# Mixture-of-experts stage: row numbers converted two chunks ahead, the down projection one chunk later, two TensorE signals per chunk

### What does this kernel compute?

```python
xt = x.reshape(-1, D)                                   # 8192 x 128
topk_vals, topk_idx = jax.lax.top_k(xt @ router_w.T, 2)
g = jax.nn.sigmoid(topk_vals)
g = g / (g.sum(axis=-1, keepdims=True) + 1e-10)
for e in range(E):
    ge = jnp.sum(jnp.where(topk_idx == e, g, jnp.zeros_like(g)), axis=-1)
    h = jax.nn.silu(xt @ w_gate[e]) * (xt @ w_up[e])
    out = out + ge[:, None] * (h @ w_down[e])
...
x = _layernorm(x + ffn(x))
```

### Which lines change?

GpSimd converts the row numbers of chunk s + 2, no longer of s + 1, between the two indirect DMAs of chunk s and after them, and those of chunks 0 and 1 ahead of the loop; the last step's `deviation` goes ahead of the results of chunk 0. TensorE turns chunk s + 3 (before, s + 2) and makes the down projection of s - 2 (before, s - 1) behind the gate and up products of chunk s; `high`, `low` and `scale` (`LATE`) shift with it. The signals `gate_ps` and `up_ps` become one behind the up products, and those of `turn` and `down` one behind the down projection. `xin` has 11 buffers in place of 8.

```diff
--- before.py
+++ after.py
@@ -46,11 +46,11 @@
 FIRST = ((KNOWN + 1) * TOP * TOK - E * (HALF - 1) + HALF - 1) // HALF
 REST = SLOT_CHUNKS - FIRST
 AHEAD = 8
-XBUF = 8
+XBUF = 11
 HBUF = 4
 RBUF = 8
 WBUF = 3
-LATE = 2
+LATE = 3
 G = 4
 C = 4
 
@@ -183,7 +183,7 @@
         w_slot = sb("w_slot", [P, WBUF, 2, 2 * HID], F32R)
         x_hi, x_lo = sb("x_hi", [P, HBUF, HALF], F32R), sb("x_lo", [P, HBUF, HALF], F32R)
         xin = sb("xin", [P, XBUF, HT, ROW])
-        sb("to_blocks_1", [P, 992])
+        sb("to_blocks_1", [P, 212])
         h_sb = sb("h_sb", [P, HBUF, 2, HALF])
         scaled_sb = sb("scaled_sb", [P, RBUF, HT, DM])
         silu_sb = sb("silu_sb", [P, 2, 2 * HALF])
@@ -241,9 +241,9 @@
         tables, table_at, filled, made_tables = sem("tables"), sem("table_at"), sem("filled"), sem("made_tables")
         fill_made, tables_begun = sem("fill_made"), sem("tables_begun")
 
-        gate_ps, up_ps, silu_done, h_done = sem("gate_ps"), sem("up_ps"), sem("silu_done"), sem("h_done")
+        gate_up_ps, silu_done, h_done = sem("gate_up_ps"), sem("silu_done"), sem("h_done")
         addressed = sem("addressed")
-        y_ps, scaled, result_out = sem("y_ps"), sem("scaled"), [sem(f"result_out{n}") for n in range(RBUF)]
+        turn_down_ps, scaled, result_out = sem("turn_down_ps"), sem("scaled"), [sem(f"result_out{n}") for n in range(RBUF)]
         final_in = [sem(f"final_in{n}") for n in range(AHEAD)]
         sum_done, shift2_done = sem("sum_done"), sem("shift2_done")
         stats2_done, mv2_done, ve2_done, rstd2_done, y_done = (
@@ -563,8 +563,8 @@
                     for t in range(HT):
                         pool.indirect_dma_start(results, bass.IndirectOffsetOnAxis(ap=result_at[s % RBUF][:, t:t + 1], axis=0),
                                                 scaled_sb[:, s % RBUF, t, :], None).then_inc(result_out[s % RBUF], 16)
-                        if s + 1 < SLOT_CHUNKS:
-                            addresses(s + 1, t)
+                        if s + 2 < SLOT_CHUNKS:
+                            addresses(s + 2, t)
 
                 def behind(i, u):
 
@@ -645,12 +645,13 @@
                 pool.memset(member[:, :, :], 0.0).then_inc(constants, 1)
                 pool.wait_ge(constants, 1)
                 all_steps(pool, step)
-                for t in range(HT):
-                    addresses(0, t)
+                for s in range(2):
+                    for t in range(HT):
+                        addresses(s, t)
                 for s in range(SLOT_CHUNKS):
-                    results_out(s)
                     if s == 0:
                         deviation(STEPS - 1)
+                    results_out(s)
                     if s == 4:
                         powers(STEPS - 1)
                     if 14 <= s < 14 + 2 * TOP * TT and s % 2 == 0:
@@ -737,19 +738,22 @@
 
                 def weights_in(s, e):
 
-                    after(act, up_ps, s + 1 - WBUF)
+                    after(act, gate_up_ps, s + 1 - WBUF)
                     settle(act)
                     act.copy(w_slot[:, s % WBUF, :, :], wgu_sb[:, e, :, :]).then_inc(w_ready, 1)
 
                 def high(s):
 
-                    act.wait_ge(xt2_ps, s + 1)
-                    after(act, up_ps, s + 1 - HBUF)
+                    if s < 3:
+                        act.wait_ge(xt2_ps, s + 1)
+                    else:
+                        act.wait_ge(turn_down_ps, s - 2)
+                    after(act, gate_up_ps, s + 1 - HBUF)
                     settle(act)
                     act.copy(x_hi[:, s % HBUF, :], turned_ps(s)).then_inc(x_high, 1)
 
                 def silu(s):
-                    act.wait_ge(gate_ps, s + 1)
+                    act.wait_ge(gate_up_ps, s + 1)
                     after(act, h_done, s - 1)
                     act.activation(silu_sb[:, s % 2, :], (score_ps, scoret_ps)[s % 2][:, 0, :], ACT.Silu).then_inc(silu_done, 1)
 
@@ -783,8 +787,11 @@
                             act.wait_ge(tables, 2)
                         e = expert_of(s + 2)
                     silu(s)
+                    if s == 0:
+                        high(2)
+                    if s + 3 < SLOT_CHUNKS:
+                        high(s + 3)
                     if s + 2 < SLOT_CHUNKS:
-                        high(s + 2)
                         weights_in(s + 2, e)
                     if s == 5:
                         x1_copy(STEPS - 1, 1)
@@ -1065,21 +1072,22 @@
                 def low(s):
 
                     dve.wait_ge(x_high, s + 1)
-                    after(dve, up_ps, s + 1 - HBUF)
+                    after(dve, gate_up_ps, s + 1 - HBUF)
                     settle(dve)
                     dve.tensor_tensor(x_lo[:, s % HBUF, :], turned_ps(s), x_hi[:, s % HBUF, :].bitcast(F32),
                                       ALU.subtract).then_inc(x_low, 1)
 
                 def hidden(s):
                     dve.wait_ge(silu_done, s + 1)
-                    dve.wait_ge(up_ps, s + 1)
-
-                    after(dve, y_ps, s + 1 - HBUF)
+                    dve.wait_ge(gate_up_ps, s + 1)
+
+                    if s >= HBUF:
+                        dve.wait_ge(turn_down_ps, s - HBUF + 3)
                     dve.tensor_tensor(h_sb[:, s % HBUF, :, :].rearrange("p c t -> p (c t)"), silu_sb[:, s % 2, :],
                                       (score_ps, scoret_ps)[s % 2][:, 1, :], ALU.mult).then_inc(h_done, 1)
 
                 def scale(s):
-                    dve.wait_ge(y_ps, s + 1)
+                    dve.wait_ge(turn_down_ps, s + 3)
 
                     after(dve, result_out[s % RBUF], 16 * HT * (s // RBUF))
                     settle(dve)
@@ -1100,8 +1108,10 @@
                     if s >= LATE:
                         scale(s - LATE)
                     hidden(s)
-                    if s + 2 < SLOT_CHUNKS:
-                        low(s + 2)
+                    if s == 0:
+                        low(2)
+                    if s + 3 < SLOT_CHUNKS:
+                        low(s + 3)
                     if s == 1:
                         residual(STEPS - 1, 1)
                     if s == 4:
@@ -1352,7 +1362,7 @@
                             if there(i + 1):
                                 bias_t(i + 1, 0)
                         if u == NU and last:
-                            turn(0)
+                            turn(0).then_inc(xt2_ps, 1)
                         if first and u == 2:
                             pe.wait_ge(constants, 1)
                         if u >= 2:
@@ -1384,7 +1394,7 @@
                         pe.wait_ge(x_low, s - 1)
                     for q in range(HT):
                         last = pe.transpose(turned_ps(s)[:, q * P:(q + 1) * P], xin[:, s % XBUF, q, 0:DM], ident[:, :])
-                    last.then_inc(xt2_ps, 1)
+                    return last
 
                 def gate_up(s):
 
@@ -1392,14 +1402,14 @@
                     pe.wait_ge(x_low, s + 1)
                     pe.wait_ge(w_ready, s + 1)
                     b, w = s % HBUF, s % WBUF
-                    for n, signal in ((0, gate_ps), (1, up_ps)):
+                    for n in range(2):
                         for hh in range(2):
                             cols = slice(n * HID + hh * P, n * HID + hh * P + P)
                             out_ps = (score_ps, scoret_ps)[s % 2][:, n, hh * HALF:(hh + 1) * HALF]
                             pe.matmul(out_ps, w_slot[:, w, 0, cols], x_lo[:, b, :], start=True, stop=False)
                             pe.matmul(out_ps, w_slot[:, w, 1, cols], x_hi[:, b, :], start=False, stop=False)
                             last = pe.matmul(out_ps, w_slot[:, w, 0, cols], x_hi[:, b, :], start=False, stop=True)
-                        last.then_inc(signal, 1)
+                    last.then_inc(gate_up_ps, 1)
 
                 def down(s, e):
                     pe.wait_ge(h_done, s + 1)
@@ -1411,7 +1421,7 @@
                         for c in range(2):
                             last = pe.matmul(y[:, cols], h_sb[:, s % HBUF, c, cols], wd_sb[:, e, c, :],
                                              start=(c == 0), stop=(c == 1))
-                    last.then_inc(y_ps, 1)
+                    return last
 
                 for k in range(2):
                     turn_x(k, k)
@@ -1428,13 +1438,13 @@
                     scores(0, 0, v, (score_ps, scoret_ps)[v % 2])
                 turn_maxima(0, 0)
                 all_steps(pe, step)
-                turn(1)
+                turn(1).then_inc(xt2_ps, 1)
                 pe.wait_ge(tables, 1)
-                e_of = None
+                e_last, e_before, e_of = None, None, None
                 for s in range(SLOT_CHUNKS):
                     if s == FIRST:
                         pe.wait_ge(tables, 2)
-                    e_before, e_of = e_of, table_value(pe, expert_at, s, E - 1)
+                    e_last, e_before, e_of = e_before, e_of, table_value(pe, expert_at, s, E - 1)
                     gate_up(s)
```

(14 more changed lines are left out.)

### What did one profiled run look like?

One profiled execution on the slowest core, in us unless ns is written; L12 is line 12 of the kernel. 1 busy time (PEld: TensorE's weight loads), 2 busy tenths in 40 slices (PEclk: granted clock), 3 DMA queues, 4 the chain that ended last, 5 costly groups with the idle time before them and its releaser, 6 DMA issues. The chain is left out here.

```text
span 808.9 us, 33384 instructions
## 1 busy us (share of the span) xinstructions
PE 668.7 (83%) x13242; PEld 514.6 (64%) x13242; DVE 502.5 (62%) x1553; ACT 367.8 (45%) x546; POOL 462.6 (57%) x624
## 2 busy tenths in 40 slices
PE   4689999999999999999999987899676998889000
PEld 1356766666666666666666665889576997878000
DVE  6736677776766867767776683568333564545066
ACT  2134444344444434444434432656334675555048
POOL 6621255465465455556547354477766677677645
PEclk9889999999999999999999997899877899999555
DMA  6892643643644454464453203222323223222197
GB/s 158 236 282 79 172 124 110 172 136 104 163 138 138 128 168 121 127 184 122 121 164 124 78 24 86 80 81 80 87 86 116 71 84 87 79 80 67 43 346 277
DMA packets 83577, 103.54 MB, mean 128 GB/s; under 512 B 15488, under 2 KB 70144, under 8 KB 83424
## 3 DMA queue, kind: packets, MB, share of 16 engines
q1 hardware_dynamic: 73344, 82.26, 35.0%
q0 software_dynamic: 8640, 17.84, 6.8%
q10 hardware_dynamic: 1440, 1.31, 0.5%
HBM read 60.12 MB, written 40.79 MB: 125 GB/s over the span
## 5 line engine op out<-in xcount | busy, mean ns | idle before, releaser
L296 POOL DMA_INDIRECT slots<-rows_sb,slot_at x128 | 128.4, 1003 | 141.4 <-PE o_ps L1288 74.7
L815 DVE TENSOR_REDUCE neg_max<-score_ps 128x16 f32<-128x1024 f32 x109 | 133.2, 1222 | 81.2 <-PE score_ps L1232 79.6
L564 POOL DMA_INDIRECT results<-scaled_sb,result_at x142 | 139.3, 981 | 75.6 <-issue 54.6
L709 ACT ACTIVATE prob<-scoret_ps 128x1024 f32<-128x1024 f32 x109 | 111.8, 1025 | 144.1 <-PE scoret_ps L1232 140.7
L1288 PE MATMUL o_ps<-v_sb,prob 128*64 128x18 f32 x2048 | 74.3, 212 | 4.3 <-issue 4.2
L742 ACT CAST w_slot<-wgu_sb 128x1024 fp32r x71 | 74.7, 1053 | 0.1
L1288 PEld LDWEIGHTS o_ps<-v_sb,prob 128*64 128x64 f32 x2048 | 70.2, 141 | 4.9 <-issue 4.8
L1242 PE MATMUL score_ps<-bias_hl,fold 128*128 128x512 f16 x218 | 66.1, 385 | 2.5 <-DVE neg_max L815 2.5
L1302 PE MATMUL ctx_ps<-diag,o_sb 128*64 128x64 f32 x896 | 53.9, 236 | 16.9 <-DVE o_sb L830 10.6
L1248 PE MATMUL scoret_ps<-bias_hl,fold 128*128 128x512 f16 x218 | 66.3, 386 | 0.6 <-ACT prob L709 0.2
L1302 PEld LDWEIGHTS ctx_ps<-diag,o_sb 128*64 128x64 f32 x896 | 39.1, 138 | 35.0 <-issue 28.4
(11 more groups left out here) (186 smaller groups left out, 1568.8 us busy)
## 6 DMA issues: line engine op xcount, KB each, us to landing
stack<-scratch SPq DMA_DIRECT2D x32, 512.0 KB
blocks<-scratch SPq DMA_DIRECT2D x126, 128.0 KB
scratch<-qk_hl SPq DMA_DIRECT2D x120, 128.0 KB
xin<-slots SPq DMA_DIRECT2D x71, 130.0 KB
blocks<-results SPq DMA_DIRECT2D x16, 512.0 KB, 6.4
x_sb<-in_x SPq DMA_DIRECT2D x16, 256.0 KB
out<-y_sb SPq DMA_DIRECT2D x16, 256.0 KB, 3.8
results<-scaled_sb,result_at POOLq DMA_INDIRECT x142
```

The costliest lines, as they stand in the source:

```text
L296: nc.gpsimd.indirect_dma_start(slots, bass.IndirectOffsetOnAxis(ap=slot_at[:, k % 2, n:n + 1], axis=0), rows_sb[:, k % 2, n // TT, n % TT, ...
L564: pool.indirect_dma_start(results, bass.IndirectOffsetOnAxis(ap=result_at[s % RBUF][:, t:t + 1], axis=0), scaled_sb[:, s % RBUF, t, :], No ...
L709: act.activation(prob[:, (par + u) % 2, :], turned_scores(i, u)[:, :, :].rearrange("p b c -> p (b c)"), ACT.Exp).then_inc(exp_done, 1)
L815: dve.tensor_reduce(neg_max[:, par, :, v, :], ps[:, :, :].rearrange("p b (h k) -> p b h k", k=W), AX_X, ALU.max, negate=True).then_inc(max ...
```

### How long did it take before?

| | |
|---|---|
| median of 3 runs | 813.75 us (811.87 to 821.87) |
| the profiled execution, its own time | 810.6 us |
| its span | 808.9 us |
| mean granted TensorE clock in the span | 0.927 |
| busy share of the span: TensorE, VectorE, ScalarE, GpSimd | 83%, 62%, 45%, 57% |
| `results` indirect DMAs on GpSimd | x142, 139.3 us busy, 75.6 us idle ahead of them |

### What was predicted before the run?

GpSimd's 3.27 us loop was taken to bound the chunk stage. A saving of 29 to 38 us, less some 3 us for the later first result and some for the router's work, left 33 us: 781 us forecast, between 768 and 798.

### What happened to the run time?

New time over old: 1.0441, so slower.

The changed kernel takes 849.57 us (median of 10 runs, 846.49 to 854.13), the kernel before 813.62 us in the same comparison. The ratio is 1.0441, with a 95% interval of 1.0406 to 1.0476: slower by 4.4%, where 4% faster was forecast. The profiled execution has a span of 844.5 us, against 808.9 us.

A forecast was written before the change was run, and what follows sets the result against it.

The forecast's parts named there:

- GpSimd's loop of 3.27 us sets the pace of the chunk stage: Chunk stage: GpSimd is the limit, repeating every 3.27 us with two indirect DMAs, two casts and gaps of 0.16 and 0.76.
- The 0.76 us gap is the wait for the cast just made, and converting earlier removes it: GpSimd's chunk loop: the next DMA waits for the second cast's signal; converting two chunks ahead cuts the loop to 2.67 to 2.81 us.
- That saving of 0.46 to 0.60 us per chunk is all on the path: 29 to 38 us: Chunk stage: over 71 chunks, less eight behind a scatter, the shorter GpSimd loop saves 29 to 38 us, since readback waits.
- TensorE's free pace: Chunk stage: where nothing holds TensorE, 175 matmul records in 20 us, at 22 per chunk, mean 2.5 us per chunk.
- The deeper feed-forward delays the first result by some 3 us: Start of the chunk stage: feeding forward one chunk deeper makes the first result a chunk later, some 3 us.
- The merged signals are worth nothing: TensorE's signals: SiLU and the high part start later but gain a chunk of slack; no gain by themselves.
- Eleven buffers give fewer idle stretches at low clock: Input buffers of the chunk stage: eleven let TensorE run further ahead, with fewer idle stretches at low clock; no size given.
- The strongest way to slower: Chunk stage: merged signals tie ScalarE and TensorE into one loop of over 3.6 us, time 832 us; slower had chance 0.03.
- The row that proved the gap to be avoidable: GpSimd's chunk loop: where a scatter lies between, the same DMA follows after only 0.30 us instead of 0.76 us.

### Why was the prediction wrong?

The main cause: without its pauses of 0.76 us, GpSimd sends its indirect DMAs of 0.98 us in long trains, one behind the other, and beside them the signals of TensorE reach the other engines up to 6 us after the matmuls' rows have ended. The engines behind TensorE starve, then GpSimd itself runs out of scaled rows. With nothing but a pause put back, through a wait that GpSimd does not need, the changed kernel took 819.9 us in place of 849.6. With the early conversion alone, and nothing else of the change, the kernel took 834.6 us against 813.8. With the indirect result DMAs replaced by plain stores from SyncE, which leave the placing by token out, it took 747.0 us, and the late signals were gone.

Point by point:

- *GpSimd's loop of 3.27 us sets the pace of the chunk stage.* Right for the kernel before: 71 DMAs went out in the 120 us from 620 to 740 us, with 2.4 us of waits for scaled rows. (That is 3.38 us per chunk; the prediction's 3.36 is a slip that changes nothing.)
- *The 0.76 us gap is the wait for the cast just made, and converting earlier removes it.* Right: the gaps became 0.16 us, and in trains the loop ran at 2.67 us per chunk.
- *That saving of 0.46 to 0.60 us per chunk is all on the path: 29 to 38 us.* This is the step that failed. It put what closer DMAs cost the other engines at nothing: it took TensorE's free pace, 2.5 us per chunk, as a property of TensorE, and that pace was read in a stretch where GpSimd paused after every two DMAs. With the pauses gone the stage took 275.9 us from first to last result, 29.3 us more, and of the 99.3 us that GpSimd was idle ahead of its result DMAs 76.4 were waits for scaled rows.
- *The deeper feed-forward delays the first result by some 3 us.* It was 5.8 us (520.7 to 526.5 us), 0.7 us of it from attention's last scatter, which was that much later. With the pause put back the first result started at 525.5 us and the stage took 247.8 us against 246.6, so the later start is most of the 0.8% that remained.
- *The merged signals are worth nothing.* Not settled, but small: with four signals per chunk put back the changed kernel took 842.1 us, 7 us less than with the merged ones and still 3.7% over the kernel before; the intervals of the two overlap.
- *Eleven buffers give fewer idle stretches at low clock.* They did not: the mean granted clock of the span was 0.915, against 0.927 before.
- *The strongest way to slower* was seen in a loop of ScalarE and TensorE through the merged signals. The kernel became slower, but not that way: with the plain stores and the merged signals still in place TensorE ran at its full pace, 175 matmul records in 20 us, and SiLU waited for TensorE 5.3 us in all.

The trace of the kernel before held the warning. The row that proved the gap to be avoidable, 0.30 us behind a scatter, came from the stretch in which the scatters make trains of five DMAs out of two (575.94, 577.28, 578.62, 579.91 and 581.22 us). And there the kernel before stalled. Its window (length, PE, PEld, DVE, ACT, POOL busy, clock, DMA, GB/s):

```profile
580.00:600.00 20.00, 12.77 (x58) 11.46 (x59) 7.06 (x20) 6.95 (x11) 13.56 (x23) 0.57 0.27 77
```

And ScalarE's longest waits in it, from the view of 520 to 770 us:

```profile
ACT silu_sb L754 <- remote: 19.6, 6, 7.4
```

58 matmul records in 20 us, at a granted clock of 0.57, and a SiLU that waited 7.4 us: the state that the change spread over the whole stage. In that kernel 25 of the 150 indirect DMAs from the first result on stood in trains of four or more (under 0.5 us from the end of one to the start of the next), in the changed one 124, with the pause put back 34, with the pause between a chunk's two DMAs 5. The kernel before also shows how lateness goes with the trains. From 530 us on ten SiLUs that had to wait stood beside a train of four or more, and seven of them started over 1.5 us after the end of their matmul's row, the latest 15.2 us after it. 31 that had to wait stood beside one or two DMAs, and none of them started over 1.2 us after it.

What stays open: where TensorE's signals and GpSimd's DMAs meet. The runs show that the signals come several us late where indirect DMAs are crowded. Beside the single DMAs and pairs of the kernel before those for SiLU were no more than 1.2 us late, and with plain stores, where only single scatters 4 us or more apart are left, none was late. The runs do not show the path, nor whether the signal alone is held up or the end of the matmul with it. Whether the unbroken train or the number of DMAs per us counts is open too: with the pause between a chunk's two DMAs some signals still came up to 2.4 us late where scatters lie between the results. And of the 36 us that the change cost, the early conversion alone gives 21; the other 15 come only with the deeper feed-forward, the buffers and the merged signals, whose shares were not separated, and with the pause put back all three together cost only 6.

### What carries over to other kernels?

A gap on the busiest engine is not free time until it is known what the other engines do in it: look for a stretch of the old trace where the gap is already missing, and read the other engines there. Where GpSimd sends indirect DMAs beside a loop that hangs on TensorE's signals, try breaking up the trains, or giving the transfers to another queue if their rows allow it; here one pause of 0.76 us for every two DMAs was worth 30 us. When a consumer of TensorE waits long after the matmul's row has ended, and the release is "remote" or an older matmul, look for when the signal arrived before the matmul is blamed.

### What did the runs show of the hardware?

- In the trains of the changed kernel TensorE's signals came up to 6.4 us after the end that its row gives (587.05 to 593.48 us; SiLU's up to 6.0 us, 585.94 to 591.97 us), and then several close together (578.61 to 578.84 us). In the kernel before, one came 15.2 us after it (576.96 to 592.12 us). In the kernel with plain stores in place of the result DMAs, all signals of TensorE matched in the trace's records from 520 to 700 us came within 0.06 us. Signals of ScalarE, VectorE and GpSimd came within 0.04 us in the kernel before and in the changed one. The trace lacks some of the signals' records, so these figures are of those that are there.
- Where TensorE waited, its granted clock was often at the lower of its two levels (1.2 GHz, 0.5 in the rows) for part of the time. The mean from 640 to 660 us was 0.78 in the changed kernel, with 109 matmul records, and 1.00 in the kernel before and in the one with plain stores, with 175. It was not so everywhere: from 680 to 700 us the changed kernel has 111 records at 1.00.
- An indirect DMA of 128 rows keeps GpSimd for 0.98 us. The Trainium skill, "DMA: Bandwidth & Descriptors", section "SWDGE vs HWDGE vs iDMA", says that for DMAs issued from GpSimd its own cores compute the descriptors and write them to rings, where SyncE's come from dedicated hardware. The trace agrees as far as the 0.98 us go, and the run with SyncE's plain stores shows none of the late signals; that the writing of descriptors is what delays TensorE's signals no run here shows.
